# Two buffers for the first two sixteenths of x, and an earlier load of the third

## The diff under test

The second sixteenth is loaded right behind the first, into one half of the products' buffer vv, which is still empty then, on a semaphore of its own; both are then normalised and stored in turn from their own buffers. The third sixteenth's load, which was issued behind all four chunks of the first eighth's rows, is issued behind the first two of them.

```diff
+        s_gx1 = sem("s_gx_second")
...
+        def sixteenth(w):
+
+            if w == 1:
+                return vv[:, 1, :, :, :].rearrange("p s b w -> p (s b w)")[:, 0:2 * CS * P]
+            return gx
+
...
             def load_map_halves(w):
 
-                if w >= 1:
+                if w >= 2:
                     sp.wait_ge(s_normed, 16 * w)
-                sp.dma_start(gx, x_maps[M * w:M * w + M].rearrange("n (b r) w -> (n b) (r w)", b=2))\
-                  .then_inc(s_gx, 16)
+                sp.dma_start(sixteenth(w), x_maps[M * w:M * w + M].rearrange("n (b r) w -> (n b) (r w)", b=2))\
+                  .then_inc(s_gx1 if w == 1 else s_gx, 16)
...
             for w in range(2):
                 load_map_halves(w)
+            for w in range(2):
                 store_map_halves(w)
-            for c in range(4):
+            for c in range(2):
+                load_rows(0, c, 0)
+            load_map_halves(2)
+            for c in range(2, 4):
                 load_rows(0, c, 0)
...
-                if ahead:
+                if ahead and t:
                     load_map_halves(2 * t + 2)
...
             def statistics(w):
-                ve.wait_ge(s_gx, 16 * (w + 1))
+                if w == 1:
+                    ve.wait_ge(s_gx1, 16)
+                else:
+                    ve.wait_ge(s_gx, 16 * max(w, 1))
+                of = sixteenth(w)
                 for i in range(4):
-                    ins = nc.vector.bn_stats(stats[:, i, :], gx[:, 512 * i:512 * i + 512])
+                    ins = nc.vector.bn_stats(stats[:, i, :], of[:, 512 * i:512 * i + 512])
...
             def normalise(w):
                 ...
+                of = sixteenth(w)
-                link(nc.vector.tensor_scalar(gx, gx, gm_[:, 0:1], gm_[:, 3:4], ALU.subtract, ALU.mult))
+                link(nc.vector.tensor_scalar(of, of, gm_[:, 0:1], gm_[:, 3:4], ALU.subtract, ALU.mult))
```

More of the change, by code:

```diff
@@ L400, in load_map_halves @@
             def load_map_halves(w):
-                if w >= 1:
+                if w >= 2:
                     sp.wait_ge(s_normed, 16 * w)
-                sp.dma_start(gx, x_maps[M * w:M * w + M].rearrange("n (b r) w -> (n b) (r w)", b=2))\
-                  .then_inc(s_gx, 16)
+                sp.dma_start(sixteenth(w), x_maps[M * w:M * w + M].rearrange("n (b r) w -> (n b) (r w)", b=2))\
+                  .then_inc(s_gx1 if w == 1 else s_gx, 16)
             def store_map_halves(w):
                 sp.wait_ge(s_norm, w + 1)
-                sp.dma_start(normed[M * w:M * w + M].rearrange("n (b r) w -> (n b) (r w)", b=2), gx)\
+                sp.dma_start(normed[M * w:M * w + M].rearrange("n (b r) w -> (n b) (r w)", b=2), sixteenth(w))\
                   .then_inc(s_normed, 16)
@@ L1299, in normalise @@
                 link(nc.vector.reciprocal(gm_[:, 3:4], gm_[:, 3:4]))
-                link(nc.vector.tensor_scalar(gx, gx, gm_[:, 0:1], gm_[:, 3:4], ALU.subtract, ALU.mult))
+                of = sixteenth(w)
+                link(nc.vector.tensor_scalar(of, of, gm_[:, 0:1], gm_[:, 3:4], ALU.subtract, ALU.mult))
                 for b in range(2):
-                    on = gx[:, H * b:H * b + 2016:M + 1]
+                    on = of[:, H * b:H * b + 2016:M + 1]
                     last = nc.vector.tensor_scalar(on, on, diag[:, b:b + 1], None, ALU.add)
```

## The computation

```python
def _gn(v, G=8, eps=1e-05):
    g = v.reshape(B_, G, C_ // G, H_, W_)
    m = jnp.mean(g, axis=(2, 3, 4), keepdims=True)
    s = jnp.var(g, axis=(2, 3, 4), keepdims=True)
    return ((g - m) / jnp.sqrt(s + eps)).reshape(v.shape)

def _L0_conv_ref(W):
    W_eps = W + EPS * I
    X = alpha * jnp.swapaxes(W_eps, -2, -1)       # alpha = 2 / (|W_eps| + 1e-8)
    for _ in range(5):
        X = X @ (2.0 * I - W_eps @ X)
    ...
    return jnp.where(invalid, jnp.linalg.pinv(W_eps), X)

x = x + _L0_conv_ref(_gn(x))
```

## Where the time went without the edit

| | |
|---|---|
| median of three runs | 2393.92 us (2389.76 to 2402.49) |
| profiled execution | 2396.22 us, span 2394.4 us |
| VectorE busy | 1723.9 us (72%) |
| TensorE matmuls busy | 1468.7 us (61%) |
| GpSimd busy | 890.7 us (37%) |
| ScalarE busy | 407.0 us (17%) |
| chain that ended last | VectorE 39%, TensorE 31%, issue 13% |

### Profiler output for the unedited kernel

One profiled execution on the slowest core, in us unless ns is written; L12 is line 12 of the kernel. 1 busy time (PEld: TensorE's weight loads), 2 busy tenths in 40 slices (PEclk: granted clock), 3 DMA queues, 4 the chain that ended last, 5 costly groups with the idle time before them and its releaser, 6 DMA issues.

```text
span 2394.4 us, 113942 instructions
## 1 busy us (share of the span) xinstructions
PE 1468.7 (61%) x52024; PEld 1320.9 (55%) x52024; DVE 1723.9 (72%) x4035; ACT 407.0 (17%) x578; POOL 890.7 (37%) x1656
## 2 busy tenths in 40 slices
PE   2165276667657656765676576667433648369993
PEld 2155266556546555654565466556333548369893
DVE  2766988878779878878887788878444247576663
ACT  0021013222312222131222113223102101000000
POOL 0324555435454534545454555545323410000000
PEclk9577578677867777777777678777666758579997
DMA  4312112240331133132303311130020200000000
GB/s 110 85 38 56 54 39 56 66 100 10 68 100 49 39 82 83 21 74 69 79 13 100 71 41 40 37 76 4 3 73 2 56 14 2 10 0 0 0 0 3
DMA packets 282446, 109.18 MB, mean 46 GB/s; under 512 B 277888, under 2 KB 277888, under 8 KB 277888
## 3 DMA queue, kind: packets, MB, share of 16 engines
q1 hardware_dynamic: 279424, 101.62, 17.5%
q10 hardware_dynamic: 2560, 0.53, 0.1%
HBM read 68.16 MB, written 33.95 MB: 43 GB/s over the span
## 4 chain that ended last, share of the span: by engine, by line
DVE 39%; PE 31%; issue 13%; POOL 7%; SPq 3%; DMA 3%; ACT 1%; ACTq 1%; DVEq 0%; POOLq 0%
PE pair L644 19%; DVE hold L1365 9%; DVE tt L1363 9%; PE pair L966 7%; DVE dn L1359 4%; POOL ll L569 3%; POOL tp L567 3%; DVE rec L1357 2%; PE pair L884 2%; DMA out_dram<-xq 2%; DVE ll L1384 1%; DVE stats L1285 1%; DVE hold L1346 1%; DVE gg L1312 1%; PE pair L973 1%
## 5 line engine op out<-in xcount | busy, mean ns | idle before, releaser
L567 POOL TENSOR_TENSOR tp<-dn,ll 128x31 f32<-128x31 f32 (+15 forms) x744 | 362.0, 487 | 637.6 <-DVE dn L1359 608.8
L569 POOL TENSOR_TENSOR ll<-ll,tp 128x31 f32<-128x31 f32 (+15 forms) x744 | 399.1, 536 | 58.3
L1365 DVE TENSOR_TENSOR hold<-hold,tt 128x961 f32<-128x961 f32 (+30 forms) x744 | 384.0, 516 | 25.7
L1363 DVE TENSOR_TENSOR tt<-hold,dn 128x961 f32<-128x961 f32 (+30 forms) x744 | 378.1, 508 | 25.6
L644 PE MATMUL pair<-vv,factor_t 32*32 32x96 f32 (+1 forms) x4096 | 146.4, 308 | 145.5 <-DVE factor_t L1390 138.2
L644 PE MATMUL pair<-rows 32*32 32x64 f32 x8192 | 171.1, 248 | 95.4 <-issue 84.1
L644 PEld LDWEIGHTS pair<-vv,factor_t 32*32 32x32 f32 x4096 | 131.8, 144 | 153.2 <-DVE factor_t L1390 139.6
L644 PEld LDWEIGHTS pair<-rows 32*32 32x32 f32 x8192 | 155.8, 127 | 108.1 <-issue 96.2
L644 PE MATMUL pair<-vv 32*32 32x64 f32 (+1 forms) x8192 | 166.8, 232 | 53.5 <-issue 47.7
L644 PE MATMUL pair<-vv,gg 32*32 32x64 f32 x8192 | 163.8, 243 | 55.1 <-issue 54.9
L644 PEld LDWEIGHTS pair<-vv,gg 32*32 32x32 f32 x8192 | 150.2, 124 | 85.6 <-issue 85.1
(11 more groups left out here) (326 smaller groups left out, 2338.9 us busy)
## 6 DMA issues: line engine op xcount, KB each, us to landing
rows<-normed SPq DMA_DIRECT2D x256, 128.0 KB, 3.2
gx<-x_dram SPq DMA_DIRECT2D x16, 1024.0 KB, 5.0
normed<-gx SPq DMA_DIRECT2D x16, 1024.0 KB, 4.3
xq<-x_dram SPq DMA_DIRECT2D x128, 128.0 KB, 3.0
out_dram<-xq SPq DMA_DIRECT2D x128, 128.0 KB, 2.5
straight<-normed ACTq DMA_DIRECT2D x16, 16.0 KB, 2.0
old<-out_dram SPq DMA_DIRECT2D x16, 16.0 KB, 1.9
xs<-x_dram ACTq DMA_DIRECT2D x16, 16.0 KB, 1.9
```

What stands on the lines that cost most here:

```text
L567: link(nc.gpsimd.tensor_tensor(area, dn[:, k, k + 1:H].unsqueeze(2).broadcast_to([P, n, m]), ll[:, k, 0:m].unsqueeze(1).broadcast_to([P, n ...
L569: link(nc.gpsimd.tensor_tensor(ll[:, k + 1:H, 0:m], ll[:, k + 1:H, 0:m], area, ALU.subtract))
L1363: link(nc.vector.tensor_tensor(area, row.unsqueeze(2).broadcast_to([P, n, n]), down.unsqueeze(1).broadcast_to([P, n, n]), ALU.mult))
L1365: link(nc.vector.tensor_tensor(rest, rest, area, ALU.subtract))
```

## Timing with the edit

New time over old: 0.9969, so close to no change.

The median is 2388.80 us (20 runs, 2380.62 to 2398.45) beside 2396.03 us for the kernel before (20 runs, 2389.76 to 2406.17): 7.2 us or 0.3% less. The ratio is 0.9969, with a 95% interval of 0.996 to 0.9979, which is 5.0 to 9.6 us less. The profiled execution took 2387.13 us, its span is 2385.4 us.

A forecast was written before the change was run, and what follows sets the result against it. Until the Gram stage's first matmuls the kernel was taken as one serial chain of load, statistics, normalisation and store. The sum was 2393.9 - 8.6 = 2385.3 us; the forecast was 2385.5 us, range 2378 to 2395.

The forecast's parts named there:

- The main term: In the prologue before the Gram stage, the second sixteenth's statistics follow at once from its own buffer, taking out 8.6 us.
- the two loads go mostly in order: At the kernel's start, both loads share the queue but go mostly in order, so the 8.6 us gain stays whole.
- The fear: At the start the two loads interleave, the first lands by 10.3 us, and the gain shrinks to about 5.8 us.
- The third sixteenth's earlier load is off the path: Around the Gram stage, the load moved behind the first two chunks of rows has slack; nothing counted for it.
- The other side: Clock shift or delayed third chunk of rows makes the time end near 2398 us; chance of slower 0.07.
- a shift of the granted clock against the stages: TensorE's granted clock moves against the stages, some running more at the lower level; time ends near 2398 us.
- a late third chunk of rows: The moved load delays the third chunk of rows and so the Gram stage by 6 us; time near 2398 us.

## Review

### Why the prediction was right, and the step that was wrong

- **The main term held.** The forecast was that the second sixteenth, with a buffer of its own, would no longer wait for the first one's store and its own load, worth 8.6 us, and that all behind would move up. Its statistics began at 15.86 us instead of 24.58 and the Gram stage (TensorE's first matmuls on the stored rows) at 31.73 instead of 40.45: 8.72 us. With the second buffer alone the Gram stage began at 31.71 us, and the kernel took 0.9948 and, measured again, 0.9978 of the time before. With the earlier third load alone nothing was gained (1.0004, interval 0.9986 to 1.0022). This is the main cause of the measured 7.2 us (2396.03 to 2388.80): a wait for a buffer in the serial prologue, taken out once.
- **That the two loads go mostly in order held.** The fear was that they interleave and the first lands at 10.3 us. It landed 4.9 us after its issue, as it had without a second load behind it, and the second 6.9 us after its own; the first statistics began at 7.46 us as against 7.45. The price of the fear was too high as well: at the measured 420 GB/s the 1 MB of one load takes about 2.5 us, so by this estimate interleaving would have added about that and not 4.8.
- **The wrong step: "The third sixteenth's earlier load is off the path ... I count nothing for it."** Its data had slack, its traffic had not. TensorE's instructions arrive in packets of 16 KB on a queue of their own (q8), and the moved load was in flight as the Gram stage began. The stage's first such packet, a refill, came 4.3 to 4.8 us after the start instead of 2.0 to 2.5, and TensorE stood still after 215 matmuls instead of 343. From the stage's start to the elimination it took 33.43 us after the change as against 31.78 before.
- **Eight profiles divide by that load alone.** With it at the stage's start (the whole change in two profiles, the earlier load with the old prologue, and the change with a further load behind it) the stage took 33.43, 33.69, 34.12 and 34.04 us. Without it there (the kernel before, the second buffer alone in two profiles, and the third load put between the two stores) it took 31.78, 32.07, 30.88 and 31.62. The means are 33.82 and 31.59, so the load costs about 2 us. The first refill divides them without overlap: 4.5 to 4.9 us after the stage's start with the load, 2.4 to 2.6 without.
- **In its old place the load can meet a refill too.** With the second buffer alone, one profile has a refill amid that load's data, in the half microsecond from 51.0 us, 19.3 to 19.8 us after the stage's start; the other has it as the data begin, 17.8 to 18.3 us after the start. The first of them is the one whose stage took 32.07 us, the other 30.88. No run was made to test this.
- **The sum with both terms:** 8.72 - 1.65 = 7.07 us, beside 7.2 us measured. That they agree so closely is partly luck, as the interval of the measured gain is 5.0 to 9.6 us. The forecast of 2385.5 us lay 3.3 us below the measured median. The missed term is 1.65 us of that, and 2.1 us are the median of the kernel before, 2396.03 over 20 runs where three runs had given 2393.92; some 0.5 us of smaller differences go the other way.
- **The other side did not come.** Neither a shift of the granted clock against the stages nor a late third chunk of rows made the kernel slower. After its start the Gram stage waited for no chunk of rows: its 11.1 us of waiting on rows all lie before the first matmul. The clock of the profiled executions was 0.753 before and 0.762 after. The lead of the change does wander along the kernel: it is 7.1 us at the first elimination, and by the issue of the stores of normalised maps 6.1 us at 145.93 us of the trace before and 11.0 us at 659.82. What sets this wandering was not tried; the granted clock was not varied.
- **Not settled:** whether the second buffer alone is faster than the whole change in the whole time. One comparison has it lower, the other higher, and 1.4 to 2.9 us at the elimination are within that scatter. With the third load between the two stores the kernel took 2381.10 us beside 2395.51, 14.4 us less, though its elimination began only 8.1 us earlier; the rest has no shown cause. How exactly the refill and the data share the DMA engines is also argued only: with a further 1 MB queued behind the moved load the refill came about 0.3 us later, which excludes that it waits for all queued data.

### What to carry to other kernels

Where a prologue is one chain of load, compute and store through a single buffer, look for storage that is still empty then; the gain is the gap that ends with the load, read off the timeline, and it comes once. When a load is moved, ask not only whether its data are wanted in time but what else is on the DMA engines at its new place: here a stage that TensorE runs at the pace of its instruction refills lost about 2 us to it, though no line names that load as what it waits for. Put such a load where the queue is idle, and expect a store beside it to take longer (4.66 us instead of 3.80 here).

### What the runs showed of the hardware

- TensorE's instructions come by the same DMA engines as the data. The page of the kernel before has 397 packets with 6.50 MB on queue q8, 16.4 KB each, which is one for every 262 of TensorE's 104048 matmuls and weight loads; in the Gram stage the batches are 128 matmuls with 128 weight loads and follow each other every 3.6 to 4.6 us, though a batch is busy for 1.99. The Trainium skill tells in "Runtime: NRT & Kernel Launch", section "Instruction fetch mechanics", of blocks of 16 KiB or 256 instructions, and the trace agrees. It also calls the cost of crossing a block mostly hidden; here it was not, with stalls of up to 2.6 us after a batch, and the measurement decides.
- At that pace the lower clock cost hardly anything. In the kernel before, the granted clock was 0.50 from 57 to 61 us, the lower level of 1.2 GHz, after matmuls had run since 40.45, and a batch took 3.64 us instead of 1.99. The next batch still began 61.72 - 57.44 = 4.28 us after it, and at the full clock 53.60 - 49.31 = 4.29 us: the slower matmuls only filled the stall.
- Two loads of 1 MB issued half a microsecond apart moved at 418 to 420 GB/s, the rate of one (422 GB/s from 3 to 5 us in the kernel before), and both were nearly through 6.7 us after the first issue. They went in order: the first landed 4.9 us after its issue, with the second behind it and without.
